# One-hot matrices of a slot table, built column by column on VectorE

## The chip, the cores and the metric

The kernel runs on one core of a Trainium2 chip as one program of five instruction streams: TensorE (PE in the profile, its weight loads PEld), VectorE (DVE), ScalarE (ACT), GpSimd (POOL) and SyncE (SP), which only starts DMA transfers. They share the core's SBUF and synchronise by semaphores. The metric is the time of one execution on the device in microseconds, the median of several runs.

## The reference

The input is 2048 tokens (8 batches of 256) of width 128. Two layers follow one another, each with a conditioning step, a mixture of experts and a residual. The change lies in the mixture of the first layer:

```python
logits = x @ gate_w                                  # 2048 x 8 experts
top_v, top_i = jax.lax.top_k(logits, 2)
top_p = jax.nn.softmax(top_v, axis=-1)
combine = zeros((T, E)).at[arange(T)[:, None], top_i].add(top_p)
g = einsum('th,ehi->tei', x, Wg); u = einsum('th,ehi->tei', x, Wu)
d = einsum('tei,eih->teh', silu(g) * u, Wd)
expert_out = einsum('te,teh->th', combine, d)
shared = silu(x @ Sg) * (x @ Su) @ Sd
return (expert_out + shared).reshape(b, s, h)
...
x = x + _L0_ffn_ref(_L0_cond_ref(x, cond_8, ...), ...)
x = x + _L1_ffn_ref(_L1_cond_ref(x, cond_8, ...), ...)   # gated MLP, attention, a second mixture, norms
```

Each token uses two of eight experts, so the kernel does not multiply all tokens by all experts. It sorts the 4096 (token, choice) pairs by expert.

## The kernel before

Every (token, choice) pair gets a position in a list that is sorted by expert and padded so that each expert begins at a multiple of 128. The list has `SLOT_TILES` = 39 tiles of 128 slots. A tile belongs to one expert: its 128 token rows are gathered, turned, multiplied by that expert's gate and up weights, passed through silu, and multiplied by the down weights.

To gather, POOL needs for every slot the number of the token in it. That inverse of the position table is a matrix product. A position is split into a low part `lo` (its slot in the tile) and a high part `hi` (its tile). For each of 2 x `NT` = 32 columns of 128 pairs, `ohlo[:, i]` is the 128 x 128 one-hot matrix of `lo`, and `ohhi[:, i]` the 128 x 39 one-hot matrix of `hi`, times the token number. The sum over i of `ohlo[:, i]`^T `ohhi[:, i]` is the table: slot by tile, the token number. It stands in `bank[4]` and is copied to `slot_tok` at L1336, which releases POOL's gathers at L470.

The order of the work around it is written out by hand for each engine:

- DVE (`vector` block): the weighted sum of conditioning weights (L1257 to L1271), the routing of the first mixture (L1292 to L1318), the split of positions (L1320 to L1323), then the two one-hot tensors in three operations (L1324 to L1326), then the expert of each tile (L1331 to L1334), the copy of the table (L1336), and further routing work, until it waits for the first turned tile (L1375).
- PE (`tensor` block): the shared expert runs in eight halves n of gate/up products, `shared_gu(n)` at L861, with the down products `shared_down` at L871 among them. `slot_table()` (L875 to L880) is called behind n = 6, so `shared_gu(7)` and the last two down products stand behind it in PE's queue. Then comes a filler product (L804) and the first turn of gathered rows (L899), and the loop over the 39 tiles.
- ACT: silu and copy of each half (L588, L589), the down product's copy (L581).
- POOL (`gpsimd` block): casts of constants to half-width types at the start (L442 to L447), one product per half n (L461), one residual addition per block (L454), and behind the product of n = 7 the gathers (L470).

`ohlo` and `ohhi` are half-precision (F16). `K("iota")` and `K("token")` are single-precision constants in SBUF. `link` makes DVE wait for its own last instruction. The semaphore `s_onehot` tells PE that the one-hot tensors are there.

Of the kernel before, what the change touches and what calls it, by code (L numbers as in the profile page):

```python
# [17 lines left out]
ALU = mybir.AluOpType  # L18
# [4 lines left out]
F16 = mybir.dt.float16  # L23
# [4 lines left out]
P = 128  # L28
B, N, D = 8, 256, 128
T = B * N  # L30
NT = T // P
# [56 lines left out]
def block_kernel(nc, xT_d, x_d, cond_d, cw_d, cmask_d, cbias_d, vecs_d, const_d, gate_d, wgu_d, wd_d,  # L88
                 sgu_d, sd_d, wexp_d, wsh_d, w1_d, w2_d, b1_d, b2_d, wqkv_d, wo_d, bqkv_d, wg_d, cols1_d, out_d):
    with ExitStack() as ctx:  # L90
        def sb(name, shape, dt=F32):
            return ctx.enter_context(nc.sbuf_tensor(name, shape, dt))

        def sem(name):
            return ctx.enter_context(nc.semaphore(name))
# [32 lines left out]
        def K(name):  # L128
            return const[:, CONST[name][0]:CONST[name][1]]
# [32 lines left out]
        ohlo = prod[:].rearrange("p a e d -> p (a e d)").bitcast(F16).rearrange("p (i s) -> p i s", s=P)  # L162
        slot_tok = sb("slot_tok", [P, SLOT_TILES], U32)
# [94 lines left out]
        with ExitStack() as gemma_ctx:  # L258
# [3 lines left out]
                          for part in ("hi", "lo"))  # L262
# [3 lines left out]
                            for part in ("hi", "lo"))  # L266
# [11 lines left out]
                             "h0_rows_ready", "h0_rows_stored", "logits_product"))  # L278
        s_ssu, s_sde = sem("shared_up_copied"), sem("shared_down_copied")
# [159 lines left out]
        def _(pool):  # L439
            nc.gpsimd.memset(hid[:], 0.0).then_inc(s_hpad, 1)  # L440
            pool.wait_ge(s_const, 16)
            nc.gpsimd.tensor_copy(before_b[:], K("before")).then_inc(s_castb, 1)  # L442
            nc.gpsimd.tensor_copy(ones_b[:], K("ones")).then_inc(s_castb, 1)
# [346 lines left out]
        def _(pe):  # L790
# [84 lines left out]
            def slot_table():  # L875

                pe.wait_ge(s_onehot, 1)
                for i in range(2 * NT):
                    last = mm(bank[4][:, 384:384 + SLOT_TILES], ohlo[:, i, :], ohhi[:, i], start=(i == 0), stop=(i == 2 * NT - 1))
                last.then_inc(s_tab, 1)  # L880
# [305 lines left out]
        def _(dve):  # L1186
# [9 lines left out]
            def row(ap, n):  # L1196
                return ap.unsqueeze(1).broadcast_to([P, n, ap.shape[-1]])

            def col(ap, n=E):
                return ap.unsqueeze(2).broadcast_to([P, ap.shape[-1], n])  # L1200
# [114 lines left out]
            for k in range(2):  # L1315
# [8 lines left out]
            v.tensor_tensor(ohlo, row(K("iota"), 2 * NT), col(lo[:], P), ALU.is_equal)  # L1324
            link(v.tensor_tensor(ohhi[:], row(K("iota")[:, 0:SLOT_TILES], 2 * NT), col(hi[:], SLOT_TILES), ALU.is_equal))
            link(v.tensor_tensor(ohhi[:].rearrange("p (k t) s -> p k t s", k=2), ohhi[:].rearrange("p (k t) s -> p k t s", k=2),  # L1326
                                 K("token").unsqueeze(1).unsqueeze(3).broadcast_to([P, 2, NT, SLOT_TILES]), ALU.mult))
            dve.sem_inc(s_onehot, 1)
# [385 lines left out]
```

## Time and profile before

| | |
|---|---|
| runs (us) | 449.46, 451.93, 451.31 |
| median (us) | 451.31 |
| profiled execution, span from first to last instruction (us) | 446.5 |
| PE busy | 373.4 us, 84% |
| DVE busy | 300.4 us, 67% |
| ACT busy | 209.6 us, 47% |
| POOL busy | 192.1 us, 43% |
| chain that ended last, by engine | PE 47%, DVE 27%, issue 9%, ACT 8%, POOL 5% |

The span is that of one execution under the profiler. A run's time holds also what lies before the first and behind the last instruction; the profile gives no figure for the profiled execution itself beyond its span, which is 4.8 us below the median of the runs. Times within the trace count from the start of the span. The duration of an instruction holds waiting for a port of the memory, and instructions of one engine may overlap by their records, so a sequence is read from start to start.

### The profile page before, as it was taken

What the parts mean: (1) busy time and instruction counts of PE and PEld (TensorE: products, weight loads), DVE (VectorE), ACT (ScalarE), POOL (GpSimd) and SP (SyncE); (2) the same over time, 40 slices, a digit from 0 to 9 for tenths busy, and PEclk for the clock granted to TensorE, in tenths of its full rate; (3) what the DMA queues carried; (4) which work ended last, traced back from release to release, by engine and by line L of the source; (5) the groups of instructions that cost most, each with busy time, mean ns of one, the idle gap of its engine ahead of it and who ended that gap; (6) DMA issues with size and microseconds to landing.
All of it is one profiled execution on the core that took longest, in us unless ns stands there. A gap on an engine that the chain in (4) does not pass through costs nothing.

```text
span 446.5 us, 8189 instructions
## 1 busy us (share of the span) xinstructions
PE 373.4 (84%) x2295; PEld 288.9 (65%) x2303; DVE 300.4 (67%) x756; ACT 209.6 (47%) x503; POOL 192.1 (43%) x240
## 2 busy tenths in 40 slices
PE   0989388999999997899889998989799988896820
PEld 0664155777777777889888988885476885652300
DVE  3979937555655545488878887866566654548895
ACT  0234243343433336367666766665665652165520
POOL 0206837343434205537777777323003510038862
PEclk9999779999999999899999999999999997999875
DMA  7947602511121311444436443306000000000001
GB/s 256 385 169 270 251 11 63 177 53 53 53 59 47 53 29 37 125 130 131 140 89 175 129 127 97 108 0 96 0 1 1 2 2 0 1 1 0 24 24 47
DMA packets 24688, 38.12 MB, mean 85 GB/s; under 512 B 3971, under 2 KB 17763, under 8 KB 24019
## 3 DMA queue, kind: packets, MB, share of 16 engines
q1 hardware_dynamic: 21843, 32.85, 23.2%
q0 software_dynamic: 2272, 4.66, 4.4%
q8 instruction: 14, 0.23, 0.2%
q10 hardware_dynamic: 544, 0.26, 0.2%
q14 instruction: 15, 0.12, 0.1%
HBM read 32.06 MB, written 5.70 MB: 85 GB/s over the span
## 4 chain that ended last, share of the span: by engine, by line
PE 47%; DVE 27%; issue 9%; ACT 8%; POOL 5%; DMA 2%; SPq 0%; another core or an unknown queue 0%; DVEq 0%; ACTq 0%; POOLq 0%
PE bank L926 6%; PE bank L909 5%; PE bank L910 5%; DVE hb_lo L1472 3%; DVE wbt L1271 3%; PE bank L918 3%; PE bank L1020 2%; PE bank L1004 2%; PE bank L1006 2%; PE bank L1005 2%; PE bank L1097 2%; PE bank L1080 2%; ACT acts L644 2%; ACT hb_hi L662 2%; PE bank L1063 2%
## 5 line engine op out<-in xcount | busy, mean ns | idle before, releaser
L1472 DVE TENSOR_TENSOR hb_lo<-acts,hb_hi 128x512 fp32r<-128x512 f32 x48 | 46.2, 962 | 23.3 <-ACT hb_hi L662 21.7
L470 POOL DMA_INDIRECT xg<-h_rows,slot_tok x39 | 37.0, 950 | 49.0 <-PE bank L899 47.4
L1004 PE MATMUL bank<-x1T_hi,w_hi 128*128 128x256 f32 x192 | 56.3, 293 | 0.8 <-DVE x1T_lo L1460 0.6
L1005 PE MATMUL bank<-x1T_lo,w_hi 128*128 128x256 f32 x192 | 54.8, 285 | 0.0
L1006 PE MATMUL bank<-x1T_hi,w_lo 128*128 128x256 f32 x192 | 54.7, 285 | 0.0
L662 ACT ACTIVATE hb_hi<-acts 128x512 fp32r<-128x512 f32 x48 | 30.3, 632 | 39.6 <-DVE acts L1488 30.3
L484 POOL DMA_INDIRECT yg<-y_rows,pos_u x32 | 36.0, 1125 | 27.3 <-DMA y_rows<-ysb 18.6
L604 ACT ACTIVATE prod<-bank 128x352 f32<-128x352 f32 x39 | 18.1, 463 | 59.5 <-PE bank L910 59.5
L1004 PEld LDWEIGHTS bank<-x1T_hi,w_hi 128*128 128x128 f32 x192 | 37.3, 194 | 2.4 <-issue 1.9
L1005 PEld LDWEIGHTS bank<-x1T_lo,w_hi 128*128 128x128 f32 x192 | 37.4, 195 | 0.0
L1006 PEld LDWEIGHTS bank<-x1T_hi,w_lo 128*128 128x128 f32 x192 | 37.2, 194 | 0.0
L1020 PE MATMUL bank<-hb_hi,d_hi 128*128 128x256 f32 x96 | 28.7, 299 | 9.3 <-DVE hb_lo L1472 7.3
L1148 PE MATMUL bank<-wbt,cw 128*128 128x512 f32 x64 | 31.0, 631 | 5.6 <-DVE acts L1636 5.6
L926 PE MATMUL bank<-wd,prod 128*128 x234 | 33.5, 279 | 2.5 <-issue 1.9
L1375 DVE COPY xgT<-bank 128x128 f32<-128x128 f32 x39 | 11.4, 292 | 34.9 <-PE bank L899 34.6
L909 PE MATMUL bank<-wgu,xgT 128*128 x78 | 30.8, 477 | 2.3 <-DVE xgT L1375 2.2
L926 PEld LDWEIGHTS bank<-wd,prod 128*128 128x128 f32 x234 | 29.2, 191 | 4.5 <-issue 4.3
L726 ACT ACTIVATE acts<-bank,nmax 128x128 f32<-128x128 f32 x64 | 22.6, 367 | 17.3 <-DVE nmax L1547 17.3
L910 PE MATMUL bank<-wgu,xgT 128*128 x78 | 29.4, 459 | 0.0
L644 ACT ACTIVATE acts<-bank 128x512 f32<-128x512 f32 x48 | 27.9, 580 | 3.2 <-PE bank L1006 3.2
L492 POOL TENSOR_TENSOR w_lo<-wk,w_hi 128x1024 fp32r<-128x1024 f32 x7 | 16.8, 2399 | 24.7 <-ACT w_hi L638 24.7
L1022 PE MATMUL bank<-hb_lo,d_hi 128*128 128x256 f32 x96 | 27.1, 283 | 0.0
(265 smaller groups left out, 927.2 us busy)
## 6 DMA issues: line engine op xcount, KB each, us to landing
wk<-in_wexp SPq DMA_DIRECT2D x16, 512.0 KB, 4.0
w12in<-in_w SPq DMA_DIRECT2D x2, 2048.0 KB
wk<-in_wexp SPq DMA_DIRECT2D x16, 256.0 KB, 2.6
wgu<-in_wgu SPq DMA_DIRECT2D x1, 2816.0 KB, 16.4
y_rows<-ysb SPq DMA_DIRECT2D x39, 64.0 KB
wd<-in_wd SPq DMA_DIRECT2D x1, 1536.0 KB, 14.8
xT<-in_xT SPq DMA_DIRECT2D x1, 1024.0 KB, 7.0
h_rows<-h0r SPq DMA_DIRECT2D x4, 256.0 KB, 2.5
```

Of the source, the lines that this page charges most:

```text
L470: nc.gpsimd.indirect_dma_start(out=xg[:, j % 4, :], out_offset=None, in_=h0_rows, in_offset=bass.IndirectOffsetOnAxis(ap=slot_tok[:, j:j + ...
L484: nc.gpsimd.indirect_dma_start(out=yg[:, b % 2, i, k, :], out_offset=None, in_=y_rows, in_offset=bass.IndirectOffsetOnAxis(ap=pos_u[:, k, ...
L644: nc.scalar.activation(gl[:, hh % 2], bank[hh % 2][:], ACT.Gelu_apprx_tanh).then_inc(s_gl, 1)
L662: nc.scalar.activation(hb_hi[:, hh % 2], hb[:, hh % 2], ACT.Copy).then_inc(s_hhi, 1)
L909: mm(bank[2 * r][:, 0:F0], xgT[:, r], wgu[:, bass.ds(e * (2 * F0), F0)], start=True, stop=True)
L910: mm(bank[2 * r + 1][:, 0:F0], xgT[:, r], wgu[:, bass.ds(e * (2 * F0) + F0, F0)], start=True, stop=True).then_inc(s_G, 1)
L926: last = mm(bank[7][:, 0:P], hidT[:, r, P * c:P * c + P], wd[:, bass.ds(e, 1), c, :].rearrange("p a d -> p (a d)"), start=(c == 0), stop=( ...
L1004: mm(o, w_hi[k][:, a:a + P], x1T_hi[:, par], start=True, stop=False)
L1005: mm(o, w_hi[k][:, a:a + P], x1T_lo[:, par], start=False, stop=False)
L1006: last = mm(o, w_lo[k][:, a:a + P], x1T_hi[:, par], start=False, stop=True)
L1020: mm(o, d_hi[k][:, a:a + P], hb_hi[:, hh % 2, n], start=(hh == 0 and c == 0), stop=False, skip_group_check=True)
L1472: v.tensor_tensor(hb_lo[:, hh % 2], hb[:, hh % 2], hb_hi[:, hh % 2].bitcast(F32), ALU.subtract).then_inc(s_hlo, 1)
```

## The change

A half-precision copy of the row 0 to 127, `iota_h`, is made once by POOL at the start, as the second of its casts. The two one-hot tensors are then built in a loop over the 32 columns. Each pass makes the 39 columns of `ohhi[:, i]` with one tensor-scalar operation of two steps (equal to `hi`, times the token number), and the 128 columns of `ohlo[:, i]` with another (equal to `lo`). Both take `lo`, `hi` and the token number as one value per partition, and both count up `s_onehot`. PE's table product i waits for 2 (i + 1).

```diff
+        iota_h = sb("iota_h", [P, P], F16)
+        s_iota = sem("iota_half_ready")
...
             nc.gpsimd.tensor_copy(before_b[:], K("before")).then_inc(s_castb, 1)
+            nc.gpsimd.tensor_copy(iota_h[:], K("iota")).then_inc(s_iota, 1)
             nc.gpsimd.tensor_copy(ones_b[:], K("ones")).then_inc(s_castb, 1)
...
             def slot_table():
-                pe.wait_ge(s_onehot, 1)
                 for i in range(2 * NT):
+                    pe.wait_ge(s_onehot, 2 * (i + 1))
                     last = mm(bank[4][:, 384:384 + SLOT_TILES], ohlo[:, i, :], ohhi[:, i], start=(i == 0), stop=(i == 2 * NT - 1))
                 last.then_inc(s_tab, 1)
...
-            v.tensor_tensor(ohlo, row(K("iota"), 2 * NT), col(lo[:], P), ALU.is_equal)
-            link(v.tensor_tensor(ohhi[:], row(K("iota")[:, 0:SLOT_TILES], 2 * NT), col(hi[:], SLOT_TILES), ALU.is_equal))
-            link(v.tensor_tensor(ohhi[:].rearrange("p (k t) s -> p k t s", k=2), ohhi[:].rearrange("p (k t) s -> p k t s", k=2),
-                                 K("token").unsqueeze(1).unsqueeze(3).broadcast_to([P, 2, NT, SLOT_TILES]), ALU.mult))
-            dve.sem_inc(s_onehot, 1)
+            dve.wait_ge(s_iota, 1)
+            for i in range(2 * NT):
+                v.tensor_scalar(ohhi[:, i], iota_h[:, 0:SLOT_TILES], hi[:, i:i + 1], K("token")[:, i % NT:i % NT + 1],
+                                ALU.is_equal, ALU.mult).then_inc(s_onehot, 1)
+                v.tensor_scalar(ohlo[:, i], iota_h[:], lo[:, i:i + 1], None, ALU.is_equal).then_inc(s_onehot, 1)
             dve.sem_inc(s_pos, 1)
```

The order of DVE's instructions where the one-hots are built, before (`prod` is the buffer that `ohlo` lies in, `const` holds the constants; a name in brackets is the semaphore waited for):

```order
L1322 CAST lo<-lo_i 128x32 [waits dve_chain]
L1323 CAST hi<-hi_i 128x32
L1324 TENSOR_TENSOR prod<-const,lo 128x4096 [waits dve_chain]
L1325 TENSOR_TENSOR ohhi<-const,hi 128x1248
L1326 TENSOR_TENSOR ohhi<-ohhi,const 128x1248 [waits dve_chain]
L1331 TENSOR_TENSOR cmp<-cnt,const 128x312 [waits dve_chain]
```

The same place on DVE after the change; the lines are numbered three higher, the last two rows shown as a pair stand 32 times in all:

```order
L1325 CAST lo<-lo_i 128x32 [waits dve_chain]
L1326 CAST hi<-hi_i 128x32
L1329 TENSOR_SCALAR ohhi<-iota_h,hi,const 128x39 [waits iota_half_ready,dve_chain]
L1331 TENSOR_SCALAR prod<-iota_h,lo 128x128
L1329 TENSOR_SCALAR ohhi<-iota_h,hi,const 128x39
```

Three operations became 64, and the wait of the third for the second is gone.

PE's queue between the last two halves of the shared expert, before:

```order
L861 MATMUL bank<-h0T,sgu 88x512
L879 MATMUL bank<-ohhi,prod 128x39 [waits onehots_ready]
L879 MATMUL bank<-ohhi,prod 128x39 x31
L861 MATMUL bank<-h0T,sgu 88x512 [waits shared_up_copied,shared_silu]
L861 MATMUL bank<-h0T,sgu 88x512
L871 MATMUL bank<-sd,acts 128x128 [waits shared_down_copied,shared_act]
```

And after:

```order
L864 MATMUL bank<-h0T,sgu 88x512
L882 MATMUL bank<-ohhi,prod 128x39 [waits onehots_ready] x32
L864 MATMUL bank<-h0T,sgu 88x512 [waits shared_up_copied,shared_silu]
L864 MATMUL bank<-h0T,sgu 88x512
L874 MATMUL bank<-sd,acts 128x128 [waits shared_down_copied,shared_act]
```

The place of the table products in PE's queue is the same; each of the 32 has a wait of its own where the first had one for all.

## Rows read from the trace of the kernel before

**Rows 1.** Chain that ended last, 40 to 70 us: start us, us, what.

```profile
46.07 5.37 DVE prod L1324
...
54.99 7.22 issue
...
62.23 1.27 POOL acts L461
...
63.54 2.05 PE bank L871 x16
...
66.56 0.32 PE bank L899
```

**Rows 2.** Timeline, 40 to 105 us, DVE and POOL: start us, us, engine, line, operation.

```profile
45.85 1.31 POOL L461 TENSOR_TENSOR acts<-sgl,cw 88x512 f32<-88x512 f32 x1 [0.45 <-issue]
...
46.07 5.37 DVE L1324 TENSOR_TENSOR prod<-const,lo 128x4096 f16<-128x4096 f32 x1
...
47.13 5.44 POOL L454 TENSOR_TENSOR xs<-h0r,xs 128x512 f32<-128x512 f32 x1
...
51.37 2.51 DVE L1325 TENSOR_TENSOR ohhi<-const,hi 128x1248 f16<-128x1248 f32 x1
52.53 2.47 POOL L461 TENSOR_TENSOR acts<-sgl,cw 88x512 f32<-88x512 f32 x1
53.91 2.40 DVE L1326 TENSOR_TENSOR ohhi<-ohhi,const 128x1248 f16<-128x1248 f16 x1
```

**Rows 3.** The same timeline, PE around the table, and the table's copy.

```profile
46.23 1.88 PE L861 MATMUL bank<-h0T,sgu 128*88 128x512 f32 x4
...
56.42 1.25 PE L879 MATMUL bank<-ohhi,prod 128*128 128x39 f16 x32 [8.32 <-DVEq L1328]
...
57.51 3.47 PE L861 MATMUL bank<-h0T,sgu 128*88 128x512 f32 x4
...
58.02 0.20 DVE L1336 CAST slot_tok<-bank 128x39 uint32<-128x39 f32 x1
```

**Rows 4.** Timelines of DVE: short operations without waits between them.

```profile
21.59 0.48 DVE L1268 TENSOR_SCALAR wbt<-cw,y_bc 128x128 f32<-128x128 f32 x2
21.99 3.76 DVE L1271 SCALAR_TENSOR_TENSOR wbt<-cw,y_bc,wbt 128x128 f32<-128x128 f32 x14
...
45.47 0.18 DVE L1320 TENSOR_SCALAR lo_i<-pos_u 128x32 uint32<-128x32 uint32 x1
45.56 0.17 DVE L1321 TENSOR_SCALAR hi_i<-pos_u 128x32 uint32<-128x32 uint32 x1
...
376.27 1.11 DVE L1247 TENSOR_SCALAR prod<-wsh,mv,rs 128x128 f32<-128x128 f32 x4
```

**Rows 5.** Instructions of line 1247: durations in ns, minimum/median/maximum, then starts.

```profile
L1247 DVE TENSOR_SCALAR prod<-wsh,mv,rs x4: 338/340/345, 376.3 to 377.0; 128x128 f32<-128x128 f32 x4
```

**Rows 6.** Timelines of DVE and POOL at 436 us, the same operation beside POOL.

```profile
436.44 3.15 DVE L1247 TENSOR_SCALAR wk<-acts,mv,rs 128x128 f32<-128x128 f32 x4
...
436.56 1.34 POOL L559 TENSOR_TENSOR wk<-wk,vecs 128x512 f32<-128x512 f32 x1 [1.76 <-ACT wk L760]
437.98 1.26 POOL L564 TENSOR_TENSOR acts<-wk,x1g 128x512 f32<-128x512 f32 x1
```

**Rows 7.** Stretches: us, busy by engine (count), granted clock, DMA share, GB/s.

```profile
53.50:54.00 0.50, 0.00 (x0) 0.00 (x0) 0.47 (x2) 0.00 (x0) 0.50 (x1) 0.50 0.00 0
...
60.50:61.00 0.50, 0.50 (x3) 0.18 (x2) 0.00 (x0) 0.00 (x0) 0.00 (x0) 0.87 0.00 0
...
368.00:368.50 0.50, 0.50 (x4) 0.50 (x4) 0.00 (x0) 0.26 (x1) 0.40 (x2) 0.50 0.00 0
```

**Rows 8.** Timeline of PE ahead of 368 us.

```profile
365.22 1.05 PE L1097 MATMUL bank<-xs,acts 128*128 128x32 f32 x8 [1.13 <-DVE wk L1567]
366.10 1.04 PE L1143 MATMUL bank<-wg,cw 128*128 128x8 f32 x8
367.00 0.63 PE L1106 MATMUL bank<-const,wk 128*128 128x128 f32 x4
```

**Rows 9.** Timelines of DVE and POOL at the casts, and DVE later.

```profile
12.92 4.21 DVE L1271 SCALAR_TENSOR_TENSOR wbt<-cw,y_bc,wbt 128x128 f32<-128x128 f32 x14
...
17.68 3.76 DVE L1271 SCALAR_TENSOR_TENSOR wbt<-cw,y_bc,wbt 128x128 f32<-128x128 f32 x14
...
12.40 0.28 POOL L443 CAST ones_b<-const 128x128 bf16<-128x128 f32 x1
```

## The prediction

> **What bounds the kernel now.** One core runs one long program, so I looked for the stage that the change touches and asked whether the chain of work that ended last runs through it. It does: between 46 and 67 us that chain goes through the DVE operations that build the one-hot matrices, a stretch in which nothing else holds the end, one POOL product, TensorE, and the first turn of gathered rows at 66.56 [rows 1]. Everything behind that turn (39 expert tiles, the gemma stage, attention, the second mixture) is chained to it, and the loads of this part are over: the DMA engines move 0 GB/s at 53.5 us and at 60.5 [rows 7]. So a delay of the turn at 66.56 is a delay of the end, one for one.
>
> Next I read the timeline of DVE and POOL side by side [rows 2]. The reader is to see an alternation. DVE's L1324 starts at 46.07 and lasts 5.37, but 4096 elements take 4.27 of that (an estimate from the two 1248-element operations below, whose free part is 1.3); it begins while a POOL product (45.85, 1.31) is still running and moves only when that ends at 47.16. POOL's next product, issued at 47.13, lasts 5.44 where a free one takes 1.27 [rows 1]: it waits for L1324 to end at 51.44. Then DVE's L1325 (51.37, 2.51) waits for it, and so on in turn. The 10.24 us from 46.07 to 56.31 are thus 6.9 us of DVE's own work and about 3.4 us in which POOL had the port that both need. The last group with short operations shows the same: four DVE operations of two scalar columns, 1.11 us when alone [rows 4], take 3.15 when two POOL products fall among them, and one DVE operation slips in between the two [rows 6].
>
> Then TensorE [rows 3]. It ends its previous product at 48.11, waits, runs the 32 table products from 56.42 (1.25 us together, 0.039 each) and the last gate/up product of the shared expert from 57.51. That one takes 3.47 us where the same four pieces took 1.88 at 46.23: the granted clock is 0.50, the 1.2 GHz level, from the long wait until just before 61 us [rows 7]. ScalarE's silu and POOL's product hang on it, and POOL's gathers stand behind that product on POOL. The table itself leaves DVE at 58.02 + 0.20, over 5 us before POOL has ended its product at 63.50, so not the table but the TensorE product queued behind it carries the chain.
>
> **The change, part by part.**
> *One more cast on POOL.* The half-precision row is made among the seven casts at 12 to 14.4 us, after which POOL waits until 33 us, so POOL itself loses nothing. DVE shares the port: its 14 operations beside the casts took 4.21, the same 14 later 3.76 [rows 9], 0.45 for the casts that fell there. One cast more: 0.1 us, and DVE's chain there leads to the end. **+0.1.** It ends long before 46 us, so the new wait for it costs nothing.
>
> *Three large DVE operations go, 64 small ones come.* What one small operation costs is the start-to-start time, not the duration. Three rows give it: two operations of 32 columns without a scalar column start 0.09 apart; two of 128 columns with one scalar column take 0.40 from 21.59 to 21.99, 0.20 each [rows 4]; four of 128 columns with two scalar columns span 1.11 with a last one of 0.340, so (1.11 - 0.34)/3 = 0.257 [rows 4, 5]. The last two differ by one scalar column: 0.057. So the operation on 39 columns with two scalar columns (hi and the token) costs between 0.09 + 2 x 0.057 = 0.204 and 0.257; it has 39 columns, so I take 0.204, from the row with 32. The one on 128 columns with one scalar column (lo) costs between 0.09 + 0.057 = 0.147 and 0.20; no row shows a one-source operation that reads and writes 16 bits, so I take the middle, 0.17. A pair is 0.374 us, 32 pairs are 12.0 us (ends: 0.351, 11.2 us; 0.457, 14.6 us).
>
> The Trainium skill ("VectorE: DVE Perf Modes", section "The perf-mode tier table") puts a tensor-scalar operation between 16-bit operands in SBUF at four elements per cycle. No row here shows it; the estimate by that page is 0.033 us of streaming for 128 columns where single precision at two per cycle needs 0.067, so 0.17 for that operation from the 0.20 of the single-precision one, and the sum would come out as it stands.
>
> POOL's three products stay (two gate products and one residual addition between 45.85 and 55), and small operations on a port that alternates wait for each of them: 1.09 for the one already running (45.85 + 1.31 less 46.07), and 1.27 for each of the two others, 3.63 together. DVE then ends at 46.07 + 0.1 + 12.0 + 3.63 = 61.8 where it ended at 56.31: **+5.5** (ends +4.7 and +8.1).
>
> *The table products move into the wait.* Each of the 32 now waits for its own pair. Dense they take 0.039 each, a pair takes ten times that, so 31 hide under DVE, and the cover goes only if DVE became faster than they are. From DVE's end to the gate/up product were 57.51 - 56.31 = 1.20 us; one weight load and one product remain, 0.11 for the signal (56.31 to 56.42) and about 0.14, so I take 0.25. **-0.95.**
>
> *What follows.* DVE's work behind the one-hots (tile experts, table, first routing) moves later by 5.5, but had over 5 us before the gathers, which move too by 4.6: still covered. On TensorE's queue the last gate/up product, two down products and the first turn stand behind the new waits, as they stood behind the one wait before. That product stays at 3.47 if the clock is down again, and I take it so: the clock was at 0.50 at 368 us after a stretch in which TensorE was recorded as busy throughout but ran only matmuls of 8 to 128 columns [rows 7, 8], and one 39-column product each 0.37 us is less. If the clock comes back later than in this execution, a down product (2.05 us in [rows 1]) is also slow, by 3.47/1.88: up to +1.7 us.
>
> Sum: +0.1 + 5.4 - 0.95 = +4.6 us (the 5.5 holds the 0.1). Against the profiled execution that is a span of 446.5 + 4.6 = 451.1; what lies around the span, 4.8 us if that execution was like the median, is left as it is. On the median: 451.31 + 4.6 = **455.9 us**.
>
> **The rivals.**
> *The cost per operation overlaps (faster).* If scalar columns are fetched while the operation before still streams, a pair costs 2 x 0.09 = 0.18, 32 pairs 5.8; DVE ends at 55.6, -0.7, and with -0.95 the time is 449.6, or 448.0 if TensorE is also left at its full clock. The side changes where 32 pairs cost 10.24 + 0.95 - 3.63 - 0.1 = 7.5 us, at 0.233 a pair. For it: the 0.09 row. Against it: the operations with scalar columns at 0.20 and 0.257, in queues as free of waits as these. 7%. The Trainium skill (same page, section "The TRN2 errata") gives a DVE operation 58 cycles beside its elements and has no term for scalar columns; the estimate by that formula is 0.165 us for a pair, about 449 us for the kernel. No row here shows a pair so cheap, and the same section advises few large operations over many small ones, which speaks against the change.
>
> *TensorE stays warm (slower by less).* If the trickle of table products keeps the granted clock at 1.00, the gate/up product takes 1.88, not 3.47: -1.6, so 454.3 (453.5 at the lower end of the pair). For it: no idle stretch is left as long as that behind 48.11. Against it: rows 7 and 8 as above. 12%. The Trainium skill ("TensorE: Matmul & The Clock Gate", section "Why this matters for your kernels") names idle gaps between bursts of matmuls as what drops the clock; by that rule the filled gap would give this rival's time.
>
> *Small operations don't queue behind POOL.* If the 16-bit operations needed no shared port, POOL's 3.63 would lie beside them: 455.9 - 3.6 = 452.3, no change. Against it: the four small operations in [rows 6] did queue. 6%.
>
> *It does not do what it says.* The products could still run after DVE if each waited for more than its pair; the counts (two signals a pair) exclude it, and it would cost only the 0.95. Left out.
>
> **How the numbers follow.** The forecast has 75%, with a range of its own from 455.1 (cheapest pair) to 460.2 (dearest pair and a late clock); a trickle with full clock 12%, no queueing 6%, overlap 7%. A range from 452.6 to 459.3 leaves out the fast rival, part of the no-queueing one and the dearest end. About 0.5%, 2.3 us, is what a measurement here can tell from no change. Slower by more: the forecast and most of the warm case, 84%. Within: no queueing and the cheapest warm end, 10%. Faster: 6%.
>
> **What would show it.** In the profile after: DVE's pairs 0.35 to 0.46 us apart where POOL is idle, three gaps of about 1.27 among them, their end near 61.8 instead of 56.3; table products spread from about 48 to 62, the last within 0.3 us of DVE's end; the gate/up product at 3.5 us (1.9 would be the warm rival); the first turn near 71 instead of 66.6, and the stages behind it unchanged in length. The prediction is wrong if pairs come under 0.23 us, or if the stage after the turn takes up the delay.

## The result and the profile after

The changed kernel takes 453.9 us (median of 20 runs, 452.4 to 458.8) where the kernel before, run beside it, takes 450.23 (20 runs). The ratio of the runs is 1.0092 with a 95% interval of 1.0068 to 1.0116: slower by 4.1 us (3.1 to 5.2). The two medians lie 3.7 us apart. The forecast was 4.6 us, on a median of 451.31.

The chain that ended last, of the kernel after (start us, us, what); it answers to [rows 1]:

```profile
48.25 1.21 DVE ohhi L1329
...
50.55 1.15 DVE prod L1331
51.70 15.09 issue
66.81 1.26 POOL acts L464
68.12 2.05 PE bank L874 x16
...
71.06 0.32 PE bank L902
```

The same chain, with 64 small DVE operations in the place of L1324 to L1326, and the first turn (L902) at 71.06 instead of 66.56. Of these 4.50 us, 1.04 are not the change's: in this execution DVE started later, when its first load landed. DVE's first instruction, after:

```profile
7.85 0.69 DVE L1260 TENSOR_TENSOR cw<-cw,cmask 128x512 f32<-128x512 f32 x1 [7.85 <-DMA vecs<-in_vecs]
```

And before:

```profile
6.81 0.69 DVE L1257 TENSOR_TENSOR cw<-cw,cmask 128x512 f32<-128x512 f32 x1 [6.81 <-DMA vecs<-in_vecs]
```

In ten of the thirteen profiles of this document DVE started between 6.76 and 6.93 us, in this one at 7.85, and in two others at 7.37 and 7.41, one of them of the kernel before with a single wait added. So the late start comes with an execution and not with the change. What follows on DVE moves with it: the cast of `hi` starts 39.08 us behind that first instruction here and 39.05 in the kernel before. So 3.46 us belong to the change at the turn.

The timeline of DVE and POOL of the kernel after (start us, us, engine, line, operation), answering to [rows 2]:

```profile
46.91 1.26 POOL L464 TENSOR_TENSOR acts<-sgl,cw 88x512 f32<-88x512 f32 x1 [0.45 <-issue]
46.93 1.28 DVE L1326 CAST hi<-hi_i 128x32 f32<-128x32 uint32 x1
48.16 1.26 POOL L457 TENSOR_TENSOR xs<-h0r,xs 128x512 f32<-128x512 f32 x1
48.25 1.21 DVE L1329 TENSOR_SCALAR ohhi<-iota_h,hi,const 128x39 f16<-128x39 f16 x1
...
50.42 1.29 POOL L464 TENSOR_TENSOR acts<-sgl,cw 88x512 f32<-88x512 f32 x1 [0.99 <-ACT cw L592]
50.46 1.29 DVE L1331 TENSOR_SCALAR prod<-iota_h,lo 128x128 f16<-128x128 f16 x1
...
52.04 0.29 DVE L1329 TENSOR_SCALAR ohhi<-iota_h,hi,const 128x39 f16<-128x39 f16 x1
52.24 0.24 DVE L1331 TENSOR_SCALAR prod<-iota_h,lo 128x128 f16<-128x128 f16 x1
52.40 0.29 DVE L1329 TENSOR_SCALAR ohhi<-iota_h,hi,const 128x39 f16<-128x39 f16 x1
...
61.68 0.25 DVE L1331 TENSOR_SCALAR prod<-iota_h,lo 128x128 f16<-128x128 f16 x1
```

Two things are to be seen. Where POOL is idle, a pair takes 52.40 - 52.04 = 0.36 us, 0.20 for the 39 columns and 0.16 for the 128, from start to start. And each of POOL's three products holds up one small operation: the cast of `hi` takes 1.28 where it took 0.17 in the kernel before, the first operation of the loop 1.21, one of the `ohlo` operations 1.29. DVE ends at 61.68 + 0.25 = 61.93.

TensorE's timeline of the kernel after, answering to [rows 3]:

```profile
47.29 1.88 PE L864 MATMUL bank<-h0T,sgu 128*88 128x512 f32 x4
49.67 0.19 PE L882 MATMUL bank<-ohhi,prod 128*128 128x39 f16 x1 [0.50 <-DVE prod L1331]
...
61.26 0.94 PE L882 MATMUL bank<-ohhi,prod 128*128 128x39 f16 x3 [0.15 <-DVE prod L1331]
62.08 3.47 PE L864 MATMUL bank<-h0T,sgu 128*88 128x512 f32 x4
65.39 1.95 PE L874 MATMUL bank<-sd,acts 88*128 88x128 f32 x16
```

Stretches of the kernel after (us, busy by engine with counts, granted clock, DMA share, GB/s), answering to [rows 7]:

```profile
50.00:51.00 1.00, 0.39 (x2) 0.19 (x2) 1.00 (x4) 0.29 (x1) 0.58 (x1) 1.00 1.07 428
...
56.00:57.00 1.00, 0.55 (x4) 0.31 (x3) 1.00 (x7) 0.00 (x0) 0.00 (x0) 0.50 0.00 0
...
65.00:66.00 1.00, 1.00 (x7) 0.65 (x7) 0.42 (x2) 0.41 (x1) 0.00 (x0) 0.90 0.00 0
```

The table products are spread over the wait, and the gate/up product starts 0.15 us behind DVE's end (1.20 before). The granted clock is 0.50, the 1.2 GHz level, at 56 us although the table products fill 0.55 of that stretch by the records, and the gate/up product takes 3.47 us as before.

### The profile page after: what moved, and what is told of

The parts are those of the page before. It is cut to its first block, busy times and chain, and to the rows that moved or that the text cites. A ratio compares the mean times of both kernels' runs of the same rounds, so it can differ in the third digit from the quotient of the medians.

```text
span 451.5 us, 8258 instructions
## 1 busy us (share of the span) xinstructions
PE 379.3 (84%) x2302; PEld 290.5 (64%) x2303; DVE 305.1 (68%) x817; ACT 209.7 (46%) x503; POOL 188.2 (42%) x241
## 4 chain that ended last, share of the span: by engine, by line
PE 48%; DVE 26%; issue 10%; ACT 7%; POOL 4%; DMA 2%; SPq 0%; DVEq 0%; ACTq 0%; POOLq 0%
PE bank L929 6%; PE bank L912 5%; PE bank L913 5%; DVE hb_lo L1475 3%; DVE wbt L1274 3%; PE bank L921 3%; PE bank L1083 3%; PE bank L1023 2%; PE bank L1100 2%; PE bank L1007 2%; PE bank L1009 2%; PE bank L1008 2%; ACT hb_hi L665 2%; ACT acts L647 2%; PE bank L1066 2%
```

## The experiments

Eleven kernels, each beside runs of the kernel before on its own chip. The times are medians; the ratio is that of the runs to those of the kernel before, not of the two medians, with its 95% interval. "Stretch" is read from the timeline: from the start of the cast of `hi` to the end of the last one-hot operation. The last two columns are the duration of the last gate/up product and the start of the first turn in the profiled execution. Three of these executions began late by their first load, and their turns hold that: after by 1.04 us, before with POOL later by 0.60, the low part with fillers by 0.56.

| kernel | us | ratio | stretch | gate/up | turn |
|---|---|---|---|---|---|
| before | 450.23 | | 10.45 | 3.47 | 66.56 |
| after | 453.9 | 1.0092 [1.0068, 1.0116] | 15.0 | 3.47 | 71.06 |
| constants for columns | 450.11 (one run) | | 9.2 | 3.50 | 65.36 |
| single-precision row | 458.12 (one run) | | 16.3 | 3.69 | 73.42 |
| one wait | 454.48 | 1.0130 [1.0094, 1.0166] | 15.0 | 2.95 | 70.60 |
| after, POOL later | 450.41 | 1.0019 [0.9986, 1.0051] | 11.9 | 3.68 | 67.21 |
| before, POOL later | 446.73 | 0.9945 [0.9914, 0.9977] | 7.5 | 2.82 | 63.57 |
| after with fillers | 450.5 | 1.0031 [1.0013, 1.0049] | 14.8 | 1.92 | 68.46 |
| before with fillers | 447.77 | 0.9948 [0.9932, 0.9965] | 10.7 | 1.93 | 64.95 |
| low part only | 452.49 | 1.0059 [1.0032, 1.0085] | 11.3 | 3.69 | 66.77 |
| low part with fillers | 448.44 | 0.9958 [0.9933, 0.9982] | 11.5 | 1.92 | 66.13 |
| six wide operations | 447.15 | 0.9926 [0.9906, 0.9946] | 7.3 | 3.67 | 64.88 |
| six wide, POOL later | 441.96 | 0.9837 [0.9805, 0.9870] | 4.1 | 1.91 | 58.80 |

### What a pair costs: constants, and a single-precision row

Theory: the pair's cost is two operations of about 0.09 us and three scalar columns of 0.057 each. Rival: small operations of this kind cost that much whatever their scalars are. The first kernel takes the columns away:

```diff
-                v.tensor_scalar(ohhi[:, i], iota_h[:, 0:SLOT_TILES], hi[:, i:i + 1], K("token")[:, i % NT:i % NT + 1],
+                v.tensor_scalar(ohhi[:, i], iota_h[:, 0:SLOT_TILES], 3.0, 0.0,
                                 ALU.is_equal, ALU.mult).then_inc(s_onehot, 1)
-                v.tensor_scalar(ohlo[:, i], iota_h[:], lo[:, i:i + 1], None, ALU.is_equal).then_inc(s_onehot, 1)
+                v.tensor_scalar(ohlo[:, i], iota_h[:], 5.0, None, ALU.is_equal).then_inc(s_onehot, 1)
```

> The changed kernel, but the 64 small operations take constants in place of the per-partition columns lo, hi and token; every slot's token number becomes 0 by that, so each gather reads row 0. Theory (an operation costs a fixed part plus 0.057 us per scalar column): a pair falls from the 0.362 us of the changed kernel by 3 x 0.057 to 0.19 us, the stretch of one-hots by 32 x 0.171 = 5.5 us, and the first turn of rows comes 5.5 us earlier relative to the start of DVE's work. Rival (the number of instructions alone costs, scalar columns are free): a pair stays at 0.36 us and the turn stays where it is.

DVE's timeline of this kernel:

```profile
48.59 0.17 DVE L1329 TENSOR_SCALAR ohhi<-iota_h 128x39 f16<-128x39 f16 x1
48.66 0.18 DVE L1331 TENSOR_SCALAR prod<-iota_h 128x128 f16<-128x128 f16 x1
48.77 0.17 DVE L1329 TENSOR_SCALAR ohhi<-iota_h 128x39 f16<-128x39 f16 x1
```

A pair is 0.180 us from start to start (48.59 to 48.77), half of the 0.362 of the kernel after. The three columns thus cost 0.182, 0.061 each, and each operation by itself says the same: the one with two columns falls from 0.200 to 0.079 us, the one with one column from 0.163 to 0.102. The Trainium skill ("VectorE: DVE Perf Modes", section "The TRN2 errata") has a fixed cost per operation and a cost per element, and the estimate by it of 0.165 us for a pair is near this run's 0.180. For the pair with columns the measured 0.362 decides. The run's total is no measure of the change: all its gathers read one row, and its first turn waits 1.02 us for the gathered rows, 10.0 us behind the gate/up product instead of 9.0. Whether the one row causes that wait is not shown; three other profiles have such a wait too (below).

The second kernel reads the single-precision constant instead of the half-precision copy:

```diff
-                v.tensor_scalar(ohhi[:, i], iota_h[:, 0:SLOT_TILES], hi[:, i:i + 1], K("token")[:, i % NT:i % NT + 1],
+                v.tensor_scalar(ohhi[:, i], K("iota")[:, 0:SLOT_TILES], hi[:, i:i + 1], K("token")[:, i % NT:i % NT + 1],
                                 ALU.is_equal, ALU.mult).then_inc(s_onehot, 1)
-                v.tensor_scalar(ohlo[:, i], iota_h[:], lo[:, i:i + 1], None, ALU.is_equal).then_inc(s_onehot, 1)
+                v.tensor_scalar(ohlo[:, i], K("iota"), lo[:, i:i + 1], None, ALU.is_equal).then_inc(s_onehot, 1)
```

> The changed kernel, but the small operations compare with the single-precision row instead of the half-precision one; outputs stay half precision. Theory (the half-precision row doubles the rate of a small operation): the 128-column operation goes from 0.163 to about 0.20 us, the 39-column one from 0.20 to about 0.21, a pair from 0.362 to 0.405 us, +1.4 us in the stretch. Rival (fixed cost hides the row's type): a pair stays at 0.36 us.

DVE's timeline:

```profile
51.32 0.29 DVE L1329 TENSOR_SCALAR ohhi<-const,hi 128x39 f16<-128x39 f32 x1
51.53 0.27 DVE L1331 TENSOR_SCALAR prod<-const,lo 128x128 f16<-128x128 f32 x1
51.73 0.29 DVE L1329 TENSOR_SCALAR ohhi<-const,hi 128x39 f16<-128x39 f32 x1
```

The pair is 0.405 us: the half-precision row is worth 0.043 a pair, 0.032 in the operation on 128 columns (0.195 to 0.163) and 0.011 in the one on 39. By the Trainium skill ("VectorE: DVE Perf Modes", section "The perf-mode tier table") the estimate for the streaming of 128 columns halves from 0.067 to 0.033 us; the two runs, 0.032 apart, agree. The stretch is 1.34 us longer, as expected (16.3 against 15.0). That this single run lies 4.2 us above the median of the kernel after has other parts: the clock came back only at 68.4 us, so that even the down product took 3.14 us instead of 1.95, and the part behind the turn was 382.9 us long instead of 380.4.

### One wait instead of 32

```diff
+                pe.wait_ge(s_onehot, 4 * NT)
                 for i in range(2 * NT):
-                    pe.wait_ge(s_onehot, 2 * (i + 1))
```

> The changed kernel with one wait of TensorE for all 64 signals, so all 32 table products run behind the one-hots. Theory (DVE sets the pace, the signals per column only hide the table): DVE's pairs stay at 0.36 us, the gate/up product starts 1.2 us behind DVE's end instead of 0.15, so +1.05 us against the changed kernel, +0.23%. Rival (the 32 waits or TensorE's reading slow DVE down): pairs get shorter than 0.35 us and the time falls.

TensorE's timeline:

```profile
61.05 1.25 PE L882 MATMUL bank<-ohhi,prod 128*128 128x39 f16 x32 [12.79 <-DVE prod L1331]
62.13 2.95 PE L864 MATMUL bank<-h0T,sgu 128*88 128x512 f32 x4
```

The pairs stay at 0.363 us, so TensorE's 32 waits and its reading between DVE's operations cost DVE nothing. DVE's 64 signals are still in this kernel; what they cost by themselves no run shows, but the pair of 0.180 with constants has them too. The table is again exposed by 1.1 us ahead of the gate/up product. In this execution half of that came back, because the clock rose 2.1 us behind the start of the gate/up product instead of 3.1 and it took 2.95. The ratio to the kernel after is 1.0130/1.0092, 0.4% slower where 0.23% was expected; the intervals overlap, so the sign is likely and the size open.

### POOL's products behind the one-hots, in both kernels

POOL's product of n = 5 waits for the last one-hot, and with it the two products behind it. For the kernel after:

```diff
                 if n >= 4:
                     pool.wait_ge(s_sdp, n // 2 - 1)
+                if n == 5:
+                    pool.wait_ge(s_onehot, 4 * NT)
```

> The changed kernel, with POOL waiting ahead of its sixth product until all one-hots are made, so that two gate products and one residual addition no longer fall into DVE's stretch. Theory (each of the three holds the port for about 1.05 us of DVE's time): the stretch loses 3.1 us, POOL still has its three products done before the seventh half needs it, so -3.1 us against the changed kernel (-0.7%), which is +1 us against the kernel before. Rival (the delay of the change is the alternation of 64 small operations with POOL, not their own cost): the stretch falls to or below that of the kernel before, time -4.5 us or more. Other rival (POOL's products become late and hold the end): no gain.

DVE and POOL of this kernel:

```profile
47.25 0.29 DVE L1331 TENSOR_SCALAR ohhi<-iota_h,hi,const 128x39 f16<-128x39 f16 x1
47.45 0.25 DVE L1333 TENSOR_SCALAR prod<-iota_h,lo 128x128 f16<-128x128 f16 x1
47.61 0.29 DVE L1331 TENSOR_SCALAR ohhi<-iota_h,hi,const 128x39 f16<-128x39 f16 x1
...
58.02 1.34 POOL L466 TENSOR_TENSOR acts<-sgl,cw 88x512 f32<-88x512 f32 x1 [12.54 <-DVE prod L1333]
```

The kernel before has the same line with a wait for its one signal:

```diff
+                if n == 5:
+                    pool.wait_ge(s_onehot, 1)
```

> The kernel before, with the same wait of POOL ahead of its sixth product until the one-hots are made. Theory: the three large operations lose the 3.4 us in which POOL had the port, so -3.3 us against the kernel before (-0.7%): the port costs large and small operations the same. Rival (only small operations lose by POOL): no change.

DVE and POOL of that kernel:

```profile
46.66 4.42 DVE L1326 TENSOR_TENSOR prod<-const,lo 128x4096 f16<-128x4096 f32 x1
51.00 1.45 DVE L1327 TENSOR_TENSOR ohhi<-const,hi 128x1248 f16<-128x1248 f32 x1
52.48 1.46 DVE L1328 TENSOR_TENSOR ohhi<-ohhi,const 128x1248 f16<-128x1248 f16 x1
...
54.17 1.27 POOL L463 TENSOR_TENSOR acts<-sgl,cw 88x512 f32<-88x512 f32 x1 [8.19 <-DVEq L1330]
```

Without POOL between them the stretches shrink by 3.1 us (after) and 2.95 us (before): the wait for POOL costs large and small operations the same. And the change stays much what it was: 1.0019 against 0.9945, 0.74% or 3.3 us, which the two intervals leave open by some 2.0 us either way. The stretches say the same: 11.9 - 7.5 = 4.4 us, less 1.05 for the hidden table. So the collisions are in the sum, but not the reason for the loss. The rows show where the reason lies, part by part. The low part: 32 x 0.163 = 5.2 us instead of 51.00 - 46.66 = 4.34, a loss of 0.9. The high part with the token number: 32 x 0.200 = 6.4 us instead of 1.48 + 1.46 = 2.94, a loss of 3.5.

### The clock: fillers on TensorE, in both kernels

Three filler products of 512 columns ahead of the table and one behind each table product:

```diff
+                pe.wait_ge(s_h0r, NB)
+                keep_warm(3, bank[7], mask_flat)
                 for i in range(2 * NT):
                     pe.wait_ge(s_onehot, 2 * (i + 1))
                     last = mm(bank[4][:, 384:384 + SLOT_TILES], ohlo[:, i, :], ohhi[:, i], start=(i == 0), stop=(i == 2 * NT - 1))
+                    if i < 2 * NT - 1:
+                        keep_warm(1, bank[7], mask_flat)
```

> The changed kernel with three filler products of 512 half-width columns ahead of the table and one behind each of its 31 first products, into a bank that is free there. Theory (the trickle of 39-column products is why the clock is at 0.50): the granted clock stays at 1.00 through the stretch, the gate/up product takes 1.9 us instead of 3.47, DVE's pairs stay at 0.36, so -1.6 us against the changed kernel. Rival (the clock falls anyway): fillers at half speed take longer than a pair, TensorE falls behind DVE and the time grows by up to 5 us.

A stretch of this kernel, to be held against 56 us of the kernel after:

```profile
56.00:57.00 1.00, 1.00 (x7) 0.34 (x6) 1.00 (x6) 0.00 (x0) 0.00 (x0) 1.00 0.00 0
```

The granted clock stays at 1.00, the 2.4 GHz level, the gate/up product takes 1.92, and from its start to the turn are 7.59 us instead of 8.98. The profile's gain is 1.4 us; the runs gain more than that, and more than was expected, 1.0031 against 1.0092, 2.7 us, with some 1.4 us either way by the two intervals. Other executions of the kernel after thus seem to lose more than the profiled one did. The runs fit that: they reach from 452.4 to 458.8, with fillers from 450.0 to 451.8. The granted clock of each run, averaged over its span, is on record too: 0.944 to 0.947 in three of the four longest, 0.954 in the profiled one, 0.962 to 0.971 with fillers. Late first loads can be a part of that spread; no profile of those executions tells.

The kernel before gets 36 fillers in its wait:

```diff
+                pe.wait_ge(s_h0r, NB)
+                keep_warm(36, bank[7], mask_flat)
                 pe.wait_ge(s_onehot, 1)
```

> The kernel before, with 36 filler products of 512 columns on TensorE in the wait ahead of the table products (some 8 us of work into an idle stretch of 8.3 us); their result is not used. DVE and POOL are as in the kernel before. Theory (the granted clock of TensorE falls in this wait, and when it comes back differs from execution to execution): the clock stays at 1.00 from 48 to 70 us, the last gate/up product takes 1.9 us where it took 3.47, the first turn comes 1.4 to 1.6 us earlier, the median lies 1.4 to 2.5 us below the kernel before, and the runs spread less. Rival (the clock's return is no cause of the spread, and the time after the turn takes up what is gained): the same median within 0.5 us and the same spread.

TensorE's timeline of it:

```profile
56.68 0.98 PE L881 MATMUL bank<-ohhi,prod 128*128 128x39 f16 x32 [0.82 <-DVEq L1330]
57.51 1.93 PE L861 MATMUL bank<-h0T,sgu 128*88 128x512 f32 x4
```

A gain of 0.5%, 2.3 us (0.9948), within what was expected. The cold gate/up product was a loss that both kernels had; with it gone on both sides the change costs 1.0031 against 0.9948, 0.83%.

### Only the low part, without and with fillers

The high part is built by two large operations first, and the low part by 32 small ones, each releasing a table product:

```diff
+            link(v.tensor_tensor(ohhi[:], row(K("iota")[:, 0:SLOT_TILES], 2 * NT), col(hi[:], SLOT_TILES), ALU.is_equal))
+            v.tensor_tensor(ohhi[:].rearrange("p (k t) s -> p k t s", k=2), ohhi[:].rearrange("p (k t) s -> p k t s", k=2),
+                            K("token").unsqueeze(1).unsqueeze(3).broadcast_to([P, 2, NT, SLOT_TILES]), ALU.mult).then_inc(s_onehot, 1)
             for i in range(2 * NT):
-                v.tensor_scalar(ohhi[:, i], iota_h[:, 0:SLOT_TILES], hi[:, i:i + 1], K("token")[:, i % NT:i % NT + 1],
-                                ALU.is_equal, ALU.mult).then_inc(s_onehot, 1)
                 v.tensor_scalar(ohlo[:, i], iota_h[:], lo[:, i:i + 1], None, ALU.is_equal).then_inc(s_onehot, 1)
```

> Only the low part of the change: the 39-column matrices in two large operations first, as before, then the 128-column ones in 32 small operations, each signalled. Theory: 32 x 0.163 = 5.2 us replace 4.27 us, +0.95 in the stretch, and the table is hidden, -1.05, so within 0.3 us of the kernel before and about 3.5 us below the changed kernel: the 39-column operations with two scalar columns carry the loss (32 x 0.20 = 6.4 us for 2.6 us). Rival (small operations lose by their number): half of the changed kernel's delay remains, about +2 us against before.

DVE's timeline:

```profile
46.08 2.41 DVE L1327 TENSOR_TENSOR ohhi<-const,hi 128x1248 f16<-128x1248 f32 x1
48.52 2.40 DVE L1328 TENSOR_TENSOR ohhi<-ohhi,const 128x1248 f16<-128x1248 f16 x1
50.85 6.29 DVE L1332 TENSOR_SCALAR prod<-iota_h,lo 128x128 f16<-128x128 f16 x32
```

A miss. The profiled execution (448.95 us) is as expected: DVE ends at 57.14, 0.83 later than before, the gate/up product starts 0.2 earlier, the turn is at 66.77. But the median is 452.49, the ratio 1.0059 or 2.6 us, and seven of the twelve runs lie at 452.4 to 453.5. None of those seven was profiled. The clock was the suspect: in this profile it came back 4.6 us behind the start of the gate/up product, in the kernel before 3.1. So the same kernel got fillers, 14 ahead of the table and one behind every second table product:

```diff
+                pe.wait_ge(s_h0r, NB)
+                keep_warm(14, bank[7], mask_flat)
                 for i in range(2 * NT):
                     pe.wait_ge(s_onehot, i + 2)
                     last = mm(bank[4][:, 384:384 + SLOT_TILES], ohlo[:, i, :], ohhi[:, i], start=(i == 0), stop=(i == 2 * NT - 1))
+                    if i < 2 * NT - 1 and i % 2:
+                        keep_warm(1, bank[7], mask_flat)
```

> The kernel with only the low one-hot built column by column, with 14 filler products of 512 columns on TensorE ahead of the table products and one behind every second of them; the fillers' result is not used. Without fillers it was 2.6 us above the kernel before in the mean of its runs, though its profiled execution was level with it. Theory (those 2.6 us are a late return of TensorE's clock in other executions): with the clock held, the time is that of the kernel before with fillers plus the 0.8 us by which DVE ends later, less about 1 us of dense table products that are now hidden: within 0.7 us of the kernel before with fillers. Rival (something else in this kernel costs 2.6 us): it stays 2 us or more above the kernel before with fillers.

0.9958, 0.5 us above the kernel before with fillers (0.9948), some 1.3 us either way by the intervals: of the 2.6 us some 2.2 are gone, as the theory had it. That points to the clock, though no profile shows an execution in which it cost them. The clocks on record of the twelve runs without fillers bear out a part of it: 0.951 on average in the seven long ones, 0.955 in the five others. With 1.00 and 0.50 as the two levels that is 3.5 us more at the lower one, and where TensorE is what is waited for, an estimate from 3.47 and 1.88 us for the same product makes it at most 1.6 us. The two groups lie 3.3 us apart, so about half of that has another cause, which stays open. The clock is not all of the scatter with fillers either: these runs still reach from 444.9 to 450.5. The profiled one is among the slowest (450.17) with the clock at 1.00 through the table and the turn, and DVE and POOL show a second source:

```profile
70.36 0.94 POOL L473 DMA_INDIRECT xg<-h_rows,slot_tok  x1 [0.31 <-issue]
...
70.81 1.82 DVE L1361 CAST cix<-cs 128x8 int32<-128x8 f32 x1
...
71.32 1.27 POOL L457 TENSOR_TENSOR xs<-h0r,xs 128x512 f32<-128x512 f32 x1
```

A cast of 8 columns takes 1.82 us beside a gather and a residual addition of POOL, 0.17 in the kernel before with fillers, and the third tile's gate/up product starts 7.2 us behind the first turn instead of 5.6. Of the 13 profiles four have this longer step (7.0 to 7.2 us: this one, the constants, the single-precision row, the six wide operations); in the other three another small operation of DVE takes 1.5 to 1.8 us at that place. In all four the first turn was released by the landing of the gathered rows, and in the nine others (5.5 to 5.7 us) it was not. From the turn to the end the profiles run from 379.1 to 383.1 us; the rest of that scatter was not traced.

### Fewer operations instead of more

The same half-precision values, but with the column number innermost, so that all inputs have neighbouring elements: a row of 0 to 127, each repeated 16 times (made beforehand by ScalarE), against `lo`, `hi` and the token numbers as half-precision values, in six operations. The diff shows these alone. Both tensors are laid out anew for it, so TensorE reads each 128 x 128 matrix in steps of 16 elements; and each half of the columns has a signal of its own, so the first 16 table products run beside the second half.

```diff
+            for k in range(2):
+                chain[0] += 1
+                v.tensor_tensor(ohhi[:, k], iota_w[:, 0:SLOT_TILES], by_slot(hi_h[:, NT * k:NT * k + NT], SLOT_TILES),
+                                ALU.is_equal).then_inc(s_dve, 1)
+            for k in range(2):
+                dve.wait_ge(s_dve, chain[0] - 1 + k)
+                v.tensor_tensor(ohhi[:, k], ohhi[:, k], by_slot(tok_h[:], SLOT_TILES), ALU.mult)
+                v.tensor_tensor(ohlo[:, k], iota_w[:], by_slot(lo_h[:, NT * k:NT * k + NT], P), ALU.is_equal).then_inc(s_onehot, 1)
```

> The one-hots by six large half-precision operations with the column number innermost (lo, hi and token numbers as half-precision values, the row of 0 to 127 repeated 16 times beforehand by ScalarE), POOL's products where they were. It tells what the large half-precision operations give without POOL moved out of the way. Theory (own work 3.9 us, and POOL's products take turns with the operations as in the kernel before): the stretch from the first one-hot operation to the last is 5 to 7.5 us instead of 10.24, the wait of TensorE shorter by 3 to 5 us; 443 to 447 us if before is 449.5. Rival (half-precision two-input operations keep the port for themselves, so POOL waits for all six and the gates behind it come later): the stretch is 4 us, but the turn of the first tile comes no earlier than with POOL moved.

DVE's timeline:

```profile
46.11 2.90 DVE L1340 TENSOR_TENSOR ohhi<-iota_w,hi_h 128x624 f16<-128x624 f16 x2
48.94 0.47 DVE L1344 TENSOR_TENSOR ohhi<-ohhi,tok_h 128x624 f16<-128x624 f16 x1
49.33 1.21 DVE L1345 TENSOR_TENSOR prod<-iota_w,lo_h 128x2048 f16<-128x2048 f16 x1
```

The first two take 2.90 where they take 0.88 without POOL (below): they too wait for POOL, so the rival (the port kept for six operations) falls. The stretch from the first one-hot operation to the last is 7.06 us, as the theory had it, and the time 2.9 us below the kernel before beside it, 0.7%, at the small end of what was expected: in the profile the gate/up product came 3.0 us earlier, but the first turn, which now waits for the gathered rows, only 1.7. Reading in steps has its price on TensorE: 16 table products take 1.48 us (50.60 to 52.08, the clock still at 1.00) where 32 took 1.25, and the gate/up product starts 1.35 us behind DVE's end in spite of the two signals.

With POOL's three products behind them (`pool.wait_ge(s_onehot, 2)` at n == 5):

> Both causes taken out of the kernel before: the one-hots are made in six large operations whose inputs and outputs are all half precision with neighbouring elements in memory (ScalarE lays out the row once, early), and POOL's three products wait until they are made. Theory (streaming at one element per cycle and the port are what the 10.2 us consist of): 8192 + 2 x 1248 elements at twice the rate give 3.5 to 4.0 us for 6.9, and the port gives back 3.3, so the stretch falls to about 4 us and the time by 6 us against the kernel before (-1.3%), less up to 2 us if TensorE loads the strided matrices more slowly. Rival (half precision does not double the rate of two-input operations): only the port's 3.3 us come back.

(The 8192 in it should read 4096, the elements of `ohlo`; 4096 + 2 x 1248 are the 6.9 us that it goes on with.) DVE and TensorE of this kernel:

```profile
46.06 0.88 DVE L1342 TENSOR_TENSOR ohhi<-iota_w,hi_h 128x624 f16<-128x624 f16 x2
46.86 0.47 DVE L1346 TENSOR_TENSOR ohhi<-ohhi,tok_h 128x624 f16<-128x624 f16 x1
47.25 1.22 DVE L1347 TENSOR_TENSOR prod<-iota_w,lo_h 128x2048 f16<-128x2048 f16 x1
...
48.52 2.99 PE L889 MATMUL bank<-ohhi,prod 128*128 128x39 f16 x32 [0.42 <-DVE prod L1347]
...
51.34 1.91 PE L871 MATMUL bank<-h0T,sgu 128*88 128x512 f32 x4
```

This version beats both kernels: 441.96 us, 1.6% (7.3 us) below the kernel before, where 1.3% was expected. DVE's own work is 3.9 us instead of 7.3, POOL is out of the way, and TensorE waits 0.42 us ahead of the first table product instead of 8.32. The clock stays at 1.00 there, and the gate/up product takes 1.91 us without any filler.

## Why the prediction was right, point by point

The direction and its cause were right: DVE's one-hots lie on the chain, and 64 small operations cost more than three large ones. Up to the first turn the terms came out 1.1 us too high in all (4.6 against 3.46). Another 0.5 us behind the turn, which the forecast put at nothing, made up for a part of that, so it is partly luck that the 4.1 us of the runs lie as near to 4.6 as they do. It is luck too that DVE's end (61.93 for 61.8), the turn (71.06 for "near 71") and the span (451.5 for 451.1) were met so closely: each holds the 1.04 us of the late first load. The terms, as forecast and as the profiles have them:

| step | forecast | measured |
|---|---|---|
| one more cast on POOL | +0.1 | +0.03 (14 DVE operations 4.24 against 4.21) |
| 32 pairs | 12.0 (0.374 each) | 11.6 (0.362 each) |
| waiting for POOL | 3.63 | 3.1 (1.11 + 0.93 + 1.05) |
| DVE's stretch, as a change | +5.4 | +4.55 (15.0 - 10.45) |
| table products hidden | -0.95 | -1.05 (0.15 us instead of 1.20) |
| gate/up product | 3.47, unchanged | 3.47 |
| first turn | +4.6 | +3.46 without the later loads |
| behind the turn | unchanged | +0.5 (380.4 against 379.9; 379.1 to 383.1 over all profiles) |

- **The pair.** Both choices held: 0.204 from the row of 32 columns plus two scalar columns measured 0.200, and the middle taken for the 128 half-precision columns, 0.17, measured 0.163. The scalar column of 0.057, a difference of two rows [rows 4, 5], is 0.061 by the run with constants. The rival with overlapping columns falls with it: its pair of 0.18 is what the operations cost when they have no columns.
- **POOL.** The count of collisions was right, three. Each cost the small operation that was caught 0.93 to 1.11 us, not a full 1.27: it was issued 0.02 to 0.09 us behind POOL's start, and its own time lies in the 1.2 to 1.3 us that it shows. [rows 6] had this price already: 3.15 - 1.11 = 2.04 us for two products, 1.02 each. For the same reason the split of the 10.24 us before was a little off, 6.9 and 3.4; the run with POOL later has 7.3 for DVE's own work, with 1.45 instead of 1.3 for an operation on 1248 elements, and 2.95 for POOL. The rival in which 16-bit operations need no port falls. As to where the loss comes from, the pair of kernels with POOL moved shows more than the prediction said: 3.3 us of loss remain without collisions, most of them in the 39-column operations, whose two scalar columns cost more than their elements.
- **The table.** Hidden as forecast; the kernel with one wait gives 1.1 us of exposure back.
- **The clock.** The warm rival fell by the profile: 3.47 us, not 1.88. The conclusion from [rows 7, 8] held: a trickle of small products went with a clock of 0.50, and one 512-column filler beside each with 1.00. The row at 368 us was weaker support than it was taken for, because TensorE had sat idle for 1.13 us just ahead of that stretch [rows 8]; the run with fillers is what shows it. The Trainium skill ("TensorE: Matmul & The Clock Gate", section "Why this matters for your kernels") names idle gaps between bursts of matmuls as what drops the clock; this trace adds that the clock also fell in a gap that held table products, and stayed at 0.50 while they filled 0.55 of the stretch by the records. What the prediction did not weigh is that the clock may come back at a different time in each execution. It named up to 1.7 us for a late return and gave it no share of the forecast; the kernel after gains 2.7 us by fillers where its profile shows 1.4, and the kernel before 2.3 where its profile shows 1.6.
- **Around the span.** I took 4.8 us as what lies around the span. In every run on record it is 1.8 to 1.9 us, as in the profiled execution of the kernel after, 453.41 - 451.5. So the profiled execution of the kernel before took some 448.3 us, 3 us less than the median beside which I set it. That changed no term, since all were differences. But the 451.31 of three runs was itself 1.1 us above the 450.23 of twenty, and with the smaller change the median after, 453.9, came out below the forecast's own range (from 455.1). By the time alone it would fit the warm rival (453.5 to 454.3) as well; what decides is the profile.
- **The sum.** The measured terms give +0.03 + 4.55 - 1.05 = +3.5 us, as the turn has it (3.46); with the 0.5 behind it 4.0, and the runs give 4.1 (3.1 to 5.2). They agree better than the scatter behind the turn would let one ask.

## What to carry to other kernels

Price an operation with per-partition scalars from start to start, and count its scalar columns: here the two columns were 0.12 of the 0.20 us of an operation on 39 elements, and folding a multiplication into 32 such operations cost more than one large operation for it (an estimate, 32 x 0.061 = 2.0 us, against 1.46). Before splitting a large elementwise operation to overlap it with a consumer, see whether the consumer's work is long enough to be worth it (1.25 us of table products here) and whether the large operation can be made cheaper in place: half-precision inputs with neighbouring elements halved it. DVE and POOL took turns here by the instruction, 3.1 us for 64 small operations and 2.95 for three large ones, so move the work that is not awaited; and look at the clock in every wait of TensorE.

## What the runs showed of the hardware

- A scalar column read per partition cost a DVE operation 0.061 us (a pair with three of them 0.362 us, without 0.180).
- A two-input DVE operation on half-precision operands with neighbouring elements took 1.14 us for 2048 elements from start to start (47.25 to 48.39), against 4.34 for 4096 with a single-precision row. But `ohhi` times the token number, half-precision elements against a broadcast single-precision value, lasted 1.46 for 1248, no less than the operation on all-single-precision inputs beside it (1.45).
- A POOL product of 1.26 us that ran beside DVE held a cast of 32 columns (1.28 us instead of 0.17), a tensor-scalar of 39 (start to start 1.12 instead of 0.20) and a tensor-tensor of 1248 (2.51 instead of 1.45) alike, by 0.9 to 1.1 us.
- The granted clock returned between 1.8 and 6.0 us behind the start of the gate/up product, over the nine profiles in which it had fallen. I have no rule for the difference.
